# One signal for several sums of TensorE, without mark instructions, in a chained graph kernel

### Which function is being tuned?

```python
x = _layernorm(x + _L0_gnn_ref(...))   # leaky_relu(al_s[src] + al_d[dst]), softmax by dst, segment_sum(h[src] * alpha)
x = _layernorm(x + _L1_gnn_ref(...))   # e = exp(-leaky_relu(...)); segment_sum(e * h[dst]) / segment_sum(e)
x = _layernorm(x + _L2_gnn_ref(...))   # s = einsum('ehd,ehd->eh', q[row], k[col]); softmax by row; segment_sum(attn * v[col])
x = _layernorm(x + _L3_gnn_ref(...))   # twice: segment_sum(h[src] * norm, dst), batch norm, relu
```

### What does the change do?

In the attention passes the matrix product of a sum signals `s_summed` only at odd chunks, once for two; in the plain passes once for four. All counts that wait on it are halved or quartered, and an addition of chunk k now waits for the sum that closes its pair or its four. TensorE's waits in `flat`, `ends`, `columns` and `back` lose the increment of `s_passed_pe` that followed each (`apart` is a wait and such an increment). The order on TensorE changes: in te, `ends` comes before sum 2, and sum 5 before `columns`; in a1e and a2e, sum 5 comes before `columns`.

```diff
                     wait(pe, s_added, t * 8 + (k - 3))
-                    pe.matmul(ps_u[k % 4][:, 0:R], onehot[b][:, k, :], summand[:, b, k, :], start=True, stop=True).then_inc(s_summed, 1)
+                    last = pe.matmul(ps_u[k % 4][:, 0:R], onehot[b][:, k, :], summand[:, b, k, :], start=True, stop=True)
+                    if k % 2 == 1:
+                        last.then_inc(s_summed, 1)
...
-                        apart(pe, s_joined, t + 1, s_passed_pe)
+                        wait(pe, s_joined, t + 1)
...
-                            apart(pe, s_fade, t, s_passed_pe)
+                            wait(pe, s_fade, t)
...
-                    apart(pe, s_local, t + 1, s_passed_pe)
-                    apart(pe, s_argument, t, s_passed_pe) if not isinstance(t, int) or t > 0 else apart(pe, s_ready, 9, s_passed_pe)
+                    wait(pe, s_local, t + 1)
+                    wait(pe, s_argument, t) if not isinstance(t, int) or t > 0 else wait(pe, s_ready, 9)
...
-                    apart(pe, s_fall, t + 1, s_passed_pe)
-                    apart(pe, s_onehot, t + 1, s_passed_pe)
+                    wait(pe, s_fall, t + 1)
+                    wait(pe, s_onehot, t + 1)
...
-                    apart(pe, s_peak, t + 1, s_passed_pe)
+                    wait(pe, s_peak, t + 1)
...
                         flat(t, b)
+                        ends(t, b)
                         sums(t - 1, n, 2)
-                        ends(t, b)
                         sums(t - 1, n, 3)
                         sums(t - 1, n, 4)
+                        sums(t - 1, n, 5)
                         columns(t, b)
-                        sums(t - 1, n, 5)
                         sums(t - 1, n, 6)
                         back(t, b)
                     elif gat:
...
                         sums(t - 1, n, 4)
+                        sums(t - 1, n, 5)
                         columns(t, b)
-                        sums(t - 1, n, 5)
                         back(t, b)
...
-                    wait(act, s_summed, t * 8 - 8)
+                    wait(act, s_summed, t * 4 - 4)
...
-                    dve.wait_ge(s_summed, t * 8 + (k + 1))
+                    dve.wait_ge(s_summed, t * 4 + (k // 2 + 1))
...
-                        pe.matmul(ps_u[k][:, 0:width], onehot[b][:, k, :], rows[:, r, k, :], start=True, stop=True).then_inc(s_summed, 1)
+                        last = pe.matmul(ps_u[k][:, 0:width], onehot[b][:, k, :], rows[:, r, k, :], start=True, stop=True)
+                        if k % 4 == 3:
+                            last.then_inc(s_summed, 1)
...
-                            dve.wait_ge(s_summed, t * 8 + (k - 7))
+                            dve.wait_ge(s_summed, t * 2 + (k // 4 - 1))
```

More of the change, by code:

```diff
@@ L1023, in weigh_last @@
                         if t > 1:
-                            apart(pool, s_summed, t * 8 - 8, s_passed)
+                            apart(pool, s_summed, t * 4 - 4, s_passed)
                         out = summand[:, b, 6:8, :].rearrange("p k (h n) -> p k h n", h=H)
@@ L1242, in weigh @@
                         dve.wait_ge(s_weight, (t + 1) * NARG)
-                        wait(dve, s_summed, t * 8 - 8)
+                        wait(dve, s_summed, t * 4 - 4)
                     ks = slice(pair * 2, pair * 2 + 2)
@@ L1464, in gather @@
                         if k % 4 == 0 and (not isinstance(t, int) or t >= RING):
-                            apart(pool, s_summed, t * 8 + (k + 4 - RING * 8), s_passed)
+                            apart(pool, s_summed, t * 2 + (k // 4 + 1 - RING * 2), s_passed)
                         pool.indirect_dma_start(
@@ L1493, in mark @@
                         act.wait_ge(s_distance, t * 8 + 8)
-                        wait(act, s_summed, t * 8 - 8)
+                        wait(act, s_summed, t * 2 - 2)
                         act.activation(onehot[b][:, :, :], distance[:, :, :], ACT.Relu, scale=-1.0, bias=1.0).then_inc(s_onehot, 1)
```

### What does the profiler show before the change?

One profiled execution on the slowest core, in us unless ns is written; L12 is line 12 of the kernel. 1 busy time (PEld: TensorE's weight loads), 2 busy tenths in 40 slices (PEclk: granted clock), 3 DMA queues, 4 the chain that ended last, 5 costly groups with the idle time before them and its releaser, 6 DMA issues. The chain is left out here.

```text
span 10053.5 us, 147164 instructions
## 1 busy us (share of the span) xinstructions
PE 6124.6 (61%) x34094; PEld 4311.7 (43%) x34094; DVE 6345.3 (63%) x19340; ACT 4397.5 (44%) x12441; POOL 6658.4 (66%) x6635
## 2 busy tenths in 40 slices
PE   3766377677887566666667677777774444233334
PEld 2443244444544555543444344454553333233334
DVE  7998799868887455554656569999982222411114
ACT  6886788633333333333333234444433333133331
POOL 3997499657775677746777436666647777377770
PEclk6998599877776555567777789999985555555557
DMA  0222022244444322234444436566532222211121
GB/s 15 74 75 87 20 75 73 70 112 129 130 131 93 77 55 55 54 47 111 128 127 128 98 126 174 173 174 175 174 106 52 53 53 53 21 27 27 27 26 29
DMA packets 464673, 862.24 MB, mean 86 GB/s; under 512 B 143440, under 2 KB 204676, under 8 KB 463748
## 3 DMA queue, kind: packets, MB, share of 16 engines
q0 software_dynamic: 226304, 550.69, 23.0%
q1 hardware_dynamic: 237572, 302.47, 10.2%
HBM read 800.57 MB, written 52.14 MB: 85 GB/s over the span
## 5 line engine op out<-in xcount | busy, mean ns | idle before, releaser
L1038 POOL DMA_INDIRECT all_Y<-table,all_row x3328 | 3272.0, 983 | 1299.9 <-issue 909.2
L557 POOL TENSOR_SCALAR all_acc<-all_Y,all_acc 128x128 f16<-128x128 f16 x1176 | 1320.5, 1135 | 227.9 <-DVE all_acc L492 152.9
L1246 DVE TENSOR_TENSOR all_Y<-all_Y 128x512 f32<-128x512 f32 (+1 forms) x1560 | 949.0, 608 | 187.5 <-issue 70.0
L1466 POOL DMA_INDIRECT g2e_rows<-table,all_row x832 | 785.6, 944 | 333.6 <-issue 252.8
L1466 POOL DMA_INDIRECT g1e_rows<-table,all_row x832 | 785.7, 944 | 266.1 <-issue 252.8
L1084 PE MATMUL be_ps_u<-all_Y,be_onehot 128*128 128x258 f32 x1664 | 665.8, 555 | 308.1 <-DVE all_acc L1258 301.4
L1482 PE MATMUL g1e_ps_u<-g1e_rows,g1e_onehot 128*128 128x128 f32 x1664 | 428.8, 439 | 630.1 <-issue 315.1
L1482 PE MATMUL g2e_ps_u<-g2e_rows,g2e_onehot 128*128 128x64 f32 x1664 | 406.5, 426 | 652.0 <-DMA g2e_rows<-table,all_row 327.1
L1510 DVE TENSOR_TENSOR all_acc<-all_acc,g1e_ps_u 128x128 f32 x832 | 240.1, 289 | 817.9 <-PE g1e_ps_u L1482 686.4
L1084 PE MATMUL a1e_ps_u<-all_Y,a1e_onehot 128*128 128x264 f32 x1664 | 728.1, 564 | 22.9 <-DVE all_acc L1258 21.5
L1510 DVE TENSOR_TENSOR all_acc<-all_acc,g2e_ps_u 128x64 f32 x832 | 184.5, 222 | 873.1 <-PE g2e_ps_u L1482 869.9
(11 more groups left out here) (504 smaller groups left out, 15310.1 us busy)
## 6 DMA issues: line engine op xcount, KB each, us to landing
all_Y<-table,all_row POOLq DMA_INDIRECT x3328
all_Y<-lows SPq DMA_DIRECT2D x196, 256.0 KB
all_Y<-codes SPq DMA_DIRECT2D x196, 256.0 KB
a1e_place_row<-places_dst SPq DMA_DIRECT2D x104, 256.0 KB
a2e_place_row<-places_dst SPq DMA_DIRECT2D x104, 256.0 KB
be_place_row<-places_src SPq DMA_DIRECT2D x104, 256.0 KB
te_place_row<-places_src SPq DMA_DIRECT2D x104, 256.0 KB, 3.7
te_flags<-flags_src SPq DMA_DIRECT2D x832, 6.0 KB
```

The source lines that it names most:

```text
L557: pool.tensor_scalar(row1[b][:, k, :], lane16[:, 0:P], row[b][:, k:k + 1], other_t[:, t * 8 + k:t * 8 + k + 1], ALU.is_equal, ALU.mult).th ...
L1038: pool.indirect_dma_start(out=rows[:, r, k, :], out_offset=None, in_=table, in_offset=bass.IndirectOffsetOnAxis(ap=order.row[:, t * 8 + k: ...
L1246: dve.tensor_tensor(out[:, :, :, 0:C], rows[:, r, ks, value_c0:value_c0 + HC].rearrange("p k (h n) -> p k h n", h=H), bc(out[:, :, :, C:C ...
L1466: pool.indirect_dma_start(out=rows[:, r, k, :], out_offset=None, in_=table, in_offset=bass.IndirectOffsetOnAxis(ap=order.row[:, t * 8 + k: ...
```

### What were the times without the change?

| | before |
|---|---|
| median of 3 runs | 10066.63 us (10066.39 to 10071.73) |
| profiled execution | 10055.24 us, span 10053.5 us |
| busy: PE, DVE, ACT, POOL | 6124.6, 6345.3, 4397.5, 6658.4 us |
| granted TensorE clock, mean | 0.71 |
| first to last sum of a1e, a2e, be, te | 2103.7 to 3220.8, 3382.4 to 4419.5, 4603.4 to 5694.8, 5957.9 to 7403.6 us |
| POOL idle before gathers of a1e (2110 to 3220 us) | 238.3 us issue, 9.1 us for DVE |
| one semaphore instruction of TensorE's queue, in the barriers | 51 ns |
| POOL idle before gathers of te (5965 to 7400 us) | 193.0 us issue, 335.7 us for DVE |

### Faster or slower?

About level: a run takes 0.15% more time than it did.

The kernel after takes 10078.9 us (median of 26 runs, 10065.38 to 10092.62), the kernel before 10064.47 us (26 runs beside them, 10047.37 to 10072.46): ratio 1.0015, interval 1.0009 to 1.0021. It is slower by 14.4 us, not by the 44 us of the forecast. The profiled execution has a span of 10080.8 us.

The account below looks back on a forecast made before the run. Five of six passes were taken as paced by GpSimd's gathers, the dot pass by VectorE and its waits. Dot pass +36 us and first pass +8 us made +44 us, 10111 us, between 10050 and 10155.

Parts of the forecast that it names:

- The direction: Whole kernel: predicted slower with chance 0.64, within 0.2% 0.2, faster 0.16.
- The term of the dot pass, +36 us: Attention pass by dot products: VectorE loses 0.35 us in each of 104 batches waiting for late columns, +36 us.
- The sums: Dot pass: four sums between ends and columns take 2.32 us, 0.58 each, so VectorE loses about 0.45 us a batch.
- The marks: Dot pass: the missing mark instructions take 0.1 us a batch off VectorE's loss of about 0.45 us.
- The way to the other side: Dot pass: marks hold TensorE's queue longer than allowed; without them some 0.3 us a batch saved, 10035 us.
- The low price of fewer signals: Dot pass: fewer signals remove work beside VectorE's path; waiting for a pair's second sum costs nothing; gain at most 2.8 us.
- the missing marks are of no use in the old order: Dot pass: the step waiting for columns loses only 2.8 us, so a shorter reply gives at most that.
- The term of the first pass, +8 us: First attention pass: one sum ahead of columns at low clock costs VectorE up to 0.5 us in some batches, +8 us.
- Next to nothing that a faster TensorE could shorten: Five of six passes, from the first: paced by GpSimd's gathers, so a faster TensorE gains next to nothing.
- 1.32 us a gather: First pass: GpSimd's pace over 812 gathers, busy 834 of 1110 us plus 238 us of issue gaps.

### Why was the prediction wrong?

**The outcome and its main cause.** The kernel got slower by 0.15% (interval 0.09 to 0.21%), 10064.5 to 10078.9 us, where 10111 us had been forecast, within 10050 to 10155. Most of it, 14.0 us in the mean of two profiles each, arose in the first attention pass (1117.0 to 1131.0 us), because more of GpSimd's gathers start while VectorE multiplies rows and weights that both lie in SBUF, and wait for its end. The pass by dot products gave 4.4 us (1448.5 to 1452.9 us), less than the 5.6 us between the two profiles of the kernel before. With the old order of sums, `ends` and `columns` put back into the changed kernel, the time was 1.0003 (0.9994 to 1.0012) of the kernel before: the first pass kept 9 of its 14 us, and the dot pass took 1442.6 us, 6 less than before (about its scatter). The lengthened gathers are thus the largest part, but the whole kernel is measurably slower only with the new order.

**The direction** was right, but the 14 us lie within the 0.2% to which the forecast gave 0.2, not beyond it, where it gave 0.64. The size was three times too large, and of the two terms the large one was wrong.

**The term of the dot pass, +36 us, was the step that failed.** It said that four sums between two small steps of TensorE (`ends` and `columns`) bring the columns 0.45 us later than VectorE needs them, less 0.1 us a batch for the missing mark instructions. That is 0.35 us in every one of 104 batches. In the changed kernel the columns come late enough to matter in 11 to 13 batches only, by some 14 us in all, and an ordinary batch loses 0.02 us. Both parts of the term were mis-sized, and a third was left out.

*The sums were priced too high.* Four sums were put at 2.32 us, from a group of four instructions of 1.16 us. That length includes the tail of the last one, which is paid once: eight instructions take 2.05 us. With the new order alone, marks kept, an ordinary batch lost 0.23 us and not 0.45.

*The marks were priced too low.* They were put at 0.1 us, by the 51 ns of a semaphore instruction. With only the two marks ahead of `ends` put back into the changed kernel, the dot pass took 1485.3 us and the kernel 10114 us, beside 1452.9 us for the changed one: 32 us. The trace shows how: `ends` starts 0.29 us after the backward scan with marks and 0.06 us without, in every batch. The records of TensorE's queue have the two marks 0.15 us apart, though each is booked with 51 ns. I had not asked that this reply starts the chain ends, four sums, columns, in which every bit moves the columns. In the new order these 0.23 us decide, in an ordinary batch, whether the columns are out before the last addition ends (6622.76 against 6622.87 us) or after it (6627.76 against 6627.66 us). The way to the other side named in the forecast, that marks hold TensorE's queue for longer than allowed, was thus true, but it saved nothing: the gain goes into the later columns of the new order, and in the old order nothing waits for the reply.

*The clock was left out.* The forecast read one batch, at the higher level of the clock, and multiplied it by 104. With the new order alone the dot pass took 1483.5 us, 35 us more than the 1448.5 us before, and the whole kernel 0.55% more (0.42 to 0.69%), which looks like the +36 us; but only 15 us of the delay of the columns lie in ordinary batches, and 50 us lie in 29 batches (in the kernel before it was 3 us in 4) in which the granted clock stood at the lower level while the sums ran (eight instructions 2.92 instead of 2.05 us). The mean clock of the pass was 0.88 there, 0.96 and 0.93 in the two profiles before, 0.95 in both of the changed kernel. That +36 came near the order's cost was luck. Why the lower level is granted more often with late columns stays open: the traces show both together and no run separates them.

**The low price of fewer signals was right.** With paired signals alone the kernel took 1.0002 (0.9993 to 1.0011) of the time. Eight instructions of the sums take 2.05 us with four signals among them and with two. The Trainium skill (TensorE: Matmul & The Clock Gate, "The cost: per-tile semaphore tail") puts some 26 ns on each increment, for matrix products on tiles of the array; these full-size products show no such cost.

**That the missing marks are of no use in the old order was right.** With them away alone the kernel took 1.0001 (0.9992 to 1.0010).

**The term of the first pass, +8 us beside 14 us measured, had the right sign by the wrong mechanism, which is luck.** It said that VectorE loses time behind a sum ahead of the columns. VectorE lost none: its wait for the columns in that pass stayed at 25.4 us with the new order alone, and with the whole change fell from 24.9 to 11.4 us, and it waited 77.5 us for gathered rows instead of 26.6. It runs closer behind the gathers than before, and its multiplications fall on the starts of gathers more often (283 of 816 instead of 217). This is one batch before, two gathers hit and one not:

```profile
2610.21 0.69 DVE L1246 TENSOR_TENSOR all_Y<-all_Y 128x512 f32<-128x512 f32 x1
2610.43 1.28 POOL L1038 DMA_INDIRECT all_Y<-table,all_row  x1 [0.30 <-issue]
2611.89 0.68 DVE L1246 TENSOR_TENSOR all_Y<-all_Y 128x512 f32<-128x512 f32 x1
2612.02 1.38 POOL L1038 DMA_INDIRECT all_Y<-table,all_row  x1 [0.30 <-issue]
...
2613.70 0.94 POOL L1038 DMA_INDIRECT all_Y<-table,all_row  x1 [0.30 <-issue]
2613.80 0.68 DVE L1246 TENSOR_TENSOR all_Y<-all_Y 128x512 f32<-128x512 f32 x1
```

A gather that starts 0.47 us ahead of the multiplication's end takes 0.34 us more than 0.94, one that starts 0.55 us ahead takes 0.44 us more, and one that starts 0.10 us before the multiplication takes 0.94 us. Over nine profiles, two each of the kernels before and after and five of versions between them, the length of the pass is 1051 to 1057 us plus the sum of these excesses (63 to 78 us), and 12.9 of the 14.0 us are excess. And it is a cause, not only a companion: with the second operand of the multiplication taken from PSUM (weights left out), as long as ever and on the starts of gathers nearly as often (201 and 246 times), the excess was 2.4 and 5.8 us in place of 63 and 77, and then the changed kernel was the faster one, 10020 beside 10036 us (its first pass by 20 us; the ranges of the two overlap by 1.5 us). The Trainium skill (SBUF — State Buffer, "SBUF: two separate sides") has it as an exclusive lock: an operation of VectorE with two SBUF inputs and one of GpSimd that reads SBUF share a port pair, and the loser waits for the whole instruction. The trace agrees: a gather reads its row numbers from SBUF, and the two gathers above are longer than 0.94 us by the time from their start to the end of the multiplication, less 0.13 and 0.11 us. The other direction, a gather that has the lock and a multiplication that waits, does not show: the multiplication at 2613.80 starts 0.10 us after a gather and keeps its 0.68 us.

**"Next to nothing that a faster TensorE could shorten"** in the passes paced by gathers was read right for the other four of them (within 2 us). But in the first pass "1.32 us a gather" was taken as a constant of GpSimd: the 1.03 us in it were already 0.94 us and, in the mean, some 0.08 us of waiting for VectorE that no wait row shows.

**What stays open** is which part of the change moves the first pass. Marks away, pairs of signals, new order: each alone gave 5 to 11 us more in its one profile, while the medians of the first and last of these, -0.8 and +50 us for the kernel, say nothing on so small a term. That the closer pursuit by VectorE sets the excess is argued, not shown: over nine profiles VectorE's wait for rows and the excess mostly rise together (26 us beside 63 to 66 us before, 62 beside 72.5 us with the marks away, 76 and 78 beside 78 us after), but the new order alone has a large excess (75.5 us) with a wait of 48 us and few such gathers (235).

### What carries over to other kernels?

A reply between two engines is worth nothing where the waiting engine has other work, and its full length where more work is put behind it in the same queue: an order change and a latency change have to be costed together, for the chain that they form. A slack or a delay read from one batch holds for batches at that granted clock: count how many stand at the lower level before multiplying. Where GpSimd's gathers pace a stage, look at the mean length of one gather and not only at what it waits for; a mean of 1.03 us where an undisturbed gather takes 0.94 hid a wait for VectorE's operations on two SBUF operands here, and a faster VectorE can meet them more often. Price a row of matrix products by its step, not by a short group's length over its count.

### What did the runs show of the hardware?

- Two semaphore instructions (a wait's mark each) ahead of a product on TensorE's queue cost 0.23 us of its reply to VectorE, 0.29 against 0.06 us, more than twice the 0.10 us of two at the 51 ns that each shows: the second starts 0.15 us after the first, and the product's weight load 0.08 us after the second.
- The granted clock of TensorE fell to its lower level in more of the dot pass when the columns were late: 346 and 358 us of 1485 us in the two versions with the new order and marks, 130 to 205 us of some 1450 us in the others. Eight instructions of the sums took 2.92 us across such a fall and 2.05 us at the higher level.
- A gather of GpSimd that starts under a VectorE multiplication of two SBUF operands is longer by up to 0.53 us: by the time from its start to the multiplication's end, less 0.12 to 0.13 us; with one operand in PSUM it is not, for the same multiplication of 0.68 us. No idle time shows in either queue: the lost time is booked as busy time of the gather.
- The other way round, a multiplication of VectorE that starts under GpSimd's own multiplication of two SBUF operands in the dot pass is the longer one, by what is left of that less 0.12 us: here, in the changed kernel with the two marks put back, it starts 0.72 us ahead of the end and takes 1.28 us instead of 0.68.

```profile
6624.84 1.08 POOL L1026 TENSOR_TENSOR all_Y<-all_Y 128x512 f32<-128x512 f32 x1
...
6625.20 1.28 DVE L1248 TENSOR_TENSOR all_Y<-all_Y 128x512 f32<-128x512 f32 x1
```

- The pass by dot products differs by some 5 us between two executions of the same kernel, the first attention pass by no more than 2 us.
